# Retention's output and the second layer's routing in one block instead of two

## The chip, the cores and the metric

The kernel is one program on 1 core of a Trainium2 chip. The metric is device time in microseconds, from the program's start to its end. Lower is better.

## What is computed

A stack of two layers works on x, 4 batches of 512 tokens with 512 features (2048 tokens, 16 tiles of 128). All is in float32. The first layer is a cross attention with quantised operands and a mixture of 64 experts. The second, where the change lies, is a retention and a mixture of 16 experts:

```python
# retention, on the normalised x (4 heads of 128)
A = jnp.maximum(jnp.abs(masked.sum(axis=0)), 1.0)
O = jnp.einsum('hst,bthe->bshe', A, V).reshape(b, s, dim)
Y = (O - mu) / jnp.sqrt(var + GN_EPS) * gn_gamma + gn_beta
W = jax.nn.relu(x @ wg_w)
return W * Y @ wo_w                      # added to x
# routing and experts, on the x normalised anew
scores = jax.nn.sigmoid(x @ router_w.T)
_, topk_idx = jax.lax.top_k(scores + e_bias[None, :], 4)
topk_w = topk_w / (topk_w.sum(axis=-1, keepdims=True) + 1e-20)
routed = sum over the 16 experts of combine * (silu(x @ g) * (x @ u)) @ d
shared = jax.nn.silu(x @ shared_gate_w.T) * (x @ shared_up_w.T) @ shared_down_w.T
return routed + shared                   # added to x
```

## The kernel before

x stays in SBUF as 16 tiles of 128 tokens (x_res). Each stage is a block of five instruction streams, one for each engine: sync (SP, it issues DMAs), gpsimd (POOL), scalar (ACT), vector (DVE) and tensor (PE). A stream is in program order, and streams wait for each other through counting semaphores. A block ends when all of its streams have ended. No planner is at work: the order in each stream is written out by hand.

After the first layer come, in this order, a layernorm block, the retention's heads (`retention_heads`, which leaves O in rt_o), `retention_out`, `route1` and `expert_tiles1`.

**`retention_out`** goes over the 16 tiles n. PE takes three float32r passes for the gate x @ wg (high and low halves of the operands, line 2199, 12 matmuls into bank n % 2), two tiles ahead. It turns the product W * Y (wy) with four transposes (line 2214) into bank 2 or 3, and multiplies by wo with 12 more matmuls into bank 4 or 5. ACT rounds xn (line 2108) and the turned tile (line 2119) to their high parts. DVE subtracts for the low parts (lines 2151 and 2156), forms wy (line 2176) and adds the product to x (line 2161). Ahead of that, DVE measures each batch of four tiles of O (line 2131), takes the inverse root from ACT's square root, and centres (line 2146); POOL then scales by gamma and beta (lines 2094 and 2096). The measuring of batch b+1 stands at the first tile of batch b, the centring two tiles at a time at its third and fourth.

**`route1`** does, for each batch of four tiles: DVE measures x (line 1187) and normalises (line 1203) into four tiles of rows; SP stores them to DRAM; PE turns them (line 1078) and scores them against the router (line 1086); ACT copies the turned tiles (line 1151) and applies the sigmoid (line 1156); DVE ranks the scores (from line 1213), makes the choices and counts them (to line 1237); PE places the tokens with two small matmuls (lines 1111 and 1112); DVE weighs (from line 1245) and finds slots (to line 1274); POOL scatters list entries, 16 indirect DMAs a batch (line 1065). At the end `place_tiles` computes a table of 79 expert tiles on DVE (from line 1280).

Between those steps stand pieces of the shared expert, in units of two tiles. A unit has four pieces: two gate pieces (line 582), each with a silu on ACT (line 599) and a multiply on DVE (line 609), and two down pieces (line 591), each with an addition to x on DVE (line 614). Six pieces stand in each batch's stretch, and the last eight behind them. Gate pieces use banks 5 and 6, down pieces 7 and 6. SP loads the router, the shared weights and all 16 experts' gate weights (768 KB each, `preload`, line 1642) at the start, then stores rows and, once the shared expert is added, x.

```python
for b in range(B):
    for p in range(SPACING):
        piece(b * SPACING + p)
        if p == 0 and b:
            choose_rest(b)
        if p == 3:
            place_batch(b)
        if p == 4 and b + 1 < B:
            turn_first(b + 1)
```

**`expert_tiles1`** then goes over the 79 expert tiles: gathering rows (line 1719), gate matmuls (line 1767), down matmuls (line 1789), adding to the output (line 1733).

Buffers: `Retention` held its arrays in two scopes, and xnT existed twice, once for each block. `Experts1`'s gate weights took their place only after the retention.

Of the kernel before, what the change touches and what calls it, by code (L numbers as in the profile page):

```python
# [5 lines left out]
F32 = mybir.dt.float32  # L6
# [8 lines left out]
P = 128  # L15
B = 4
# [523 lines left out]
class Shared:  # L540
# [25 lines left out]

    def tensor(self, pe, u, piece, xT, xT_in, arrived):

        nc, bank, n = self.nc, self.pg.bank, self.n
        if piece < n:  # L570
            c, (o, w) = piece, self.parts[piece]
            if c == 0:
                pe.wait_ge(xT_in, arrived)
            elif c == 1:
                pe.wait_ge(self.summed, 2 * u + 1)
            else:
                pe.wait_ge(self.multiplied, u * n + c - 1)
            if w < P:
                pe.sem_inc(self.waited, 1)
            for half in range(2):  # L580
                for k in range(KC):
                    last = nc.tensor.matmul(bank[5 + c % 2][0:w, half * UNIT:(half + 1) * UNIT],  # L582
# [3 lines left out]
        else:  # L586
            t = piece - n
            if t == 0:
                pe.wait_ge(self.multiplied, u * n + n)
            for c, (o, w) in enumerate(self.parts):  # L590
                last = nc.tensor.matmul(bank[7 - t][:], self.hT[0:w, c, t * P:(t + 1) * P], self.down[0:w, c, :],  # L591
                                        start=(c == 0), stop=(c == n - 1))
            last.then_inc(self.downed, 1)

    def scalar(self, act, u, piece):
        if piece < self.n:
            w = self.parts[piece][1]
            act.wait_ge(self.gated, u * self.n + piece + 1)
            self.nc.scalar.activation(self.silu[0:w, piece % 2, :], self.pg.bank[5 + piece % 2][0:w, 0:UNIT],
                                      ACT.Silu).then_inc(self.silued, 1)  # L600

    def vector(self, v, u, piece):
        nc, bank, x = self.nc, self.pg.bank, self.pg.x
        if piece < self.n:
            w = self.parts[piece][1]
            v.wait_ge(self.silued, u * self.n + piece + 1)
            if piece == 0:
                v.wait_ge(self.downed, 2 * u + 1)
            nc.vector.tensor_tensor(self.hT[0:w, piece, :], self.silu[0:w, piece % 2, :],  # L609
                                    bank[5 + piece % 2][0:w, UNIT:2 * UNIT], ALU.mult).then_inc(self.multiplied, 1)  # L610
        else:
            t = piece - self.n
            v.wait_ge(self.downed, 2 * u + t + 2)
            nc.vector.tensor_tensor(x[:, 2 * u + t, :], x[:, 2 * u + t, :], bank[7 - t][:],  # L614
# [354 lines left out]
def route1(pg, shared, experts):  # L969

    nc, x, bank, dram = pg.nc, pg.x, pg.bank, pg.dram
    E, K = E1, K1
    PIECES = shared.n + 2
    with ExitStack() as ctx:
        def sb(n, shape, dt=F32):  # L980
            return pg.sb(ctx, "r1_" + n, shape, dt)

        xnT = sb("xnT", [P, KC, T])
        xh = sb("normed", [P, TB, D])
        router = sb("router", [P, KC, E])
        bias = sb("bias", [P, E])
        stats = sb("stats", [P, TB, 6])
        mv = sb("mv", [P, NT, 2])
        var = sb("var", [P, NT])
        sd = sb("sd", [P, NT])  # L990
        rs = sb("rs", [P, NT])
        tmp = sb("tmp", [P, NT])
        scores = sb("scores", [P, 2, TB, E])
        value = sb("value", [P, TB, E])
        top = sb("top", [P, TB, 8])
        top_at = sb("top_at", [P, TB, 8], U32)
        at = sb("at", [P, TB, 8])
        chosen = sb("chosen", [P, TB, K, E], BF16)
        work = sb("work", [P, TB, K, E])
        of_choice = sb("of_choice", [P, TB, K, E])  # L1000
        share = sb("share", [P, TB, K])
        count = sb("count", [P, TB, E])
        mask = sb("mask", [P, TB, E], BF16)
        before = sb("before", [P, TB + 1, E], BF16)
        slot = sb("slot", [P, TB, K])
        total = sb("total", [P, TB])
        slots = sb("slots", [P, NT, K], I32)
        entries = sb("entries", [P, NT, K, 2], I32)
        ends = sb("ends", [P, 2, E])
        ends_i = sb("ends_i", [P, E], I32)  # L1010
        after = sb("after", [P, N_TILES1, E])
        te = sb("te", [P, N_TILES1])
        begin = sb("begin", [P, N_TILES1])
        first = sb("first", [P, N_TILES1])
# [1323 lines left out]
```

## Time and profile before

| | us |
|---|---|
| median of 3 runs | 1618.55 |
| the runs | 1615.84, 1618.55, 1619.39 |
| the profiled execution's own time | 1614.28 |
| its span | 1612.3 |
| PE busy | 1337.8 (83%) |
| DVE busy | 512.1 (32%) |
| ACT busy | 396.4 (25%) |
| POOL busy | 645.6 (40%) |

The span is cut into stretches, in microseconds from its start. PEclk is the granted TensorE clock as a share of the full one. PE is TensorE's matmuls, PEld its weight loads, SPq the issue of DMAs by SP. In a timeline, a bracket at a row's end gives the idle time of the engine before it and what ended it. L1767 is line 1767 of the kernel. A row's names are output<-inputs, and "x8" counts instructions; a float32 matmul counts as two.

### The profile page before, as it was taken

How to read it: one execution, taken by the hardware profiler on the slowest of the kernel's cores; microseconds unless marked ns; L12 is line 12 of the kernel's file. 1: busy time of each engine (PE TensorE's matmuls, PEld its weight loads, DVE VectorE, ACT ScalarE, POOL GpSimd, SP SyncE). 2: the span in 40 equal slices, each digit the busy share in tenths (PEclk: the TensorE clock that was granted, in tenths of full speed). 3: DMA queues.
4: the chain of work that ended last, by engine and by line, in shares of the span. 5: the costliest groups of instructions: out<-in, count | busy, mean ns of one | idle time of the engine just before them, and what ended most of it. 6: DMA issues, size and time to landing. Idle time of an engine off the chain costs nothing. (4 is left out here: it accounts for less than half of the span.)

```text
span 1612.3 us, 18901 instructions
## 1 busy us (share of the span) xinstructions
PE 1337.8 (83%) x5772; PEld 817.6 (51%) x5775; DVE 512.1 (32%) x1357; ACT 396.4 (25%) x673; POOL 645.6 (40%) x607
## 2 busy tenths in 40 slices
PE   0158999499999989985389989788858999999997
PEld 0136676255454554552354467656534555555553
DVE  7875764011111111110631277446611111111111
ACT  3642331011111111110342211123102333333332
POOL 4230577423233332331531054116723555555553
PEclk9677999799999999998699999889979999999999
DMA  9037420179999999992813000375157665555644
GB/s 364 26 139 288 160 80 1 30 284 379 359 380 367 364 368 367 366 364 65 313 53 157 13 0 1 129 287 75 39 145 145 95 106 101 95 99 94 114 72 59
DMA packets 92607, 279.87 MB, mean 174 GB/s; under 512 B 26956, under 2 KB 29516, under 8 KB 78432
## 3 DMA queue, kind: packets, MB, share of 16 engines
q1 hardware_dynamic: 62032, 224.46, 38.2%
q0 software_dynamic: 30496, 54.43, 18.8%
q8 instruction: 41, 0.67, 0.2%
q14 instruction: 38, 0.31, 0.1%
HBM read 228.37 MB, written 54.74 MB: 176 GB/s over the span
## 5 line engine op out<-in xcount | busy, mean ns | idle before, releaser
L1767 PE MATMUL bank<-e_gate_up,x_res 128*128 x632 | 220.1, 492 | 2.8 <-ACT x_res L1815 2.8
L1733 POOL DMA_INDIRECT out<-x_res,e_entries x79 | 124.4, 1574 | 178.8 <-ACT x_res L1827 96.9
L1540 PE MATMUL bank<-e_gate_up,e_xT 128*64 128x352 f32 x1024 | 159.9, 464 | 0.7 <-ACT e_xT L1582 0.7
L582 PE MATMUL bank<-r_xnT,s_gate_up 128*128 128x256 f32 (+2 forms) x640 | 152.3, 397 | 7.4 <-DVE x_res L614 7.4
L1789 PE MATMUL bank<-e_down,x_res 96*128 x316 | 150.9, 600 | 8.4 <-SPq L1709 6.6
L1767 PEld LDWEIGHTS bank<-e_gate_up,x_res 128*128 128x128 f32 x632 | 115.0, 192 | 67.9 <-issue 6.1
L1495 POOL DMA_INDIRECT total<-e_y,e_targets x64 | 91.9, 1435 | 143.4 <-ACT e_y L1591 133.7
L582 PEld LDWEIGHTS bank<-r_xnT,s_gate_up 128*128 128x128 f32 (+2 forms) x640 | 115.6, 184 | 39.9 <-issue 12.2
L591 PE MATMUL bank<-s_down,s_hT 128*128 128x512 f32 (+2 forms) x256 | 122.1, 618 | 10.2 <-DVE s_hT L609 10.2
L707 POOL DMA_INDIRECT list<-r_entries,r_slots x96 | 94.7, 986 | 88.5 <-DVE r_entries L930 60.5
L1540 PEld LDWEIGHTS bank<-e_gate_up,e_xT 128*64 128x64 f32 x1024 | 81.6, 138 | 81.4 <-issue 50.7
L1614 DVE TENSOR_TENSOR e_h<-e_silu,bank 128x352 f32<-128x352 f32 x32 | 16.7, 521 | 288.9 <-ACT e_silu L1586 288.9
L1065 POOL DMA_INDIRECT list<-r_entries,r_slots x64 | 63.8, 996 | 96.2 <-DVE r_slots L1274 77.6
L1719 POOL DMA_INDIRECT x_res<-rows,e_entries x79 | 82.5, 1044 | 47.3 <-issue 22.1
L1845 DVE TENSOR_TENSOR x_res<-x_res,bank 128x192 f32<-128x192 f32 x79 | 28.0, 354 | 217.7 <-ACT x_res L1821 217.7
L582 PE MATMUL bank<-e_s_xT,s_gate_up 128*128 128x256 f32 (+1 forms) x384 | 88.9, 384 | 0.0
L1559 PE MATMUL bank<-e_down,e_hT 128*64 128x512 f32 x256 | 62.0, 603 | 29.7 <-DVE e_hT L1620 23.9
L591 PEld LDWEIGHTS bank<-s_down,s_hT 128*128 128x128 f32 (+2 forms) x256 | 45.9, 192 | 73.9 <-issue 60.5
L582 PEld LDWEIGHTS bank<-e_s_xT,s_gate_up 128*128 128x128 f32 (+1 forms) x384 | 67.9, 181 | 23.7 <-issue 11.8
L1827 ACT ACTIVATE x_res<-bank,e_entries 128x512 f32<-128x512 f32 x79 | 54.3, 688 | 102.1 <-PE bank L1789 97.2
L1789 PEld LDWEIGHTS bank<-e_down,x_res 96*128 96x128 f32 x316 | 54.2, 191 | 48.2 <-issue 47.9
L1851 DVE COPY x_res<-bank 96x256 f32<-96x256 f32 x79 | 33.2, 421 | 139.3 <-PE bank L1777 139.3
(278 smaller groups left out, 1845.1 us busy)
## 6 DMA issues: line engine op xcount, KB each, us to landing
e_gate_up<-in_gate_up SPq DMA_DIRECT2D x64, 1408.0 KB, 9.9
e_down<-in_down SPq DMA_DIRECT2D x32, 1024.0 KB, 13.3
e_down_rest<-in_down_rest SPq DMA_DIRECT2D x32, 384.0 KB, 16.9
e_gate_up<-in_gate_up SPq DMA_DIRECT2D x16, 768.0 KB, 18.1
total<-xa_zeros SPq DMA_DIRECT2D x32, 256.0 KB, 3.1
rows<-r_normed SPq DMA_DIRECT2D x32, 256.0 KB, 4.0
e_down<-in_down SPq DMA_DIRECT2D x16, 384.0 KB, 14.5
x_res<-in_x SPq DMA_DIRECT2D x4, 1024.0 KB, 8.9
```

What stands on the lines that cost most here:

```text
L582: last = nc.tensor.matmul(bank[5 + c % 2][0:w, half * UNIT:(half + 1) * UNIT], self.gate_up[:, k, half * self.width + o:half * self.width ...
L591: last = nc.tensor.matmul(bank[7 - t][:], self.hT[0:w, c, t * P:(t + 1) * P], self.down[0:w, c, :], start=(c == 0), stop=(c == n - 1))
L707: nc.gpsimd.indirect_dma_start(out=dram["list0"], out_offset=bass.IndirectOffsetOnAxis(ap=slots[:, n, k:k + 1], axis=0), in_=entries[:, n, ...
L1065: nc.gpsimd.indirect_dma_start(out=dram["list1"], out_offset=bass.IndirectOffsetOnAxis(ap=slots[:, n, k:k + 1], axis=0), in_=entries[:, n, ...
L1495: nc.gpsimd.indirect_dma_start(out=dram[f"total0_{e}"], out_offset=bass.IndirectOffsetOnAxis(ap=targets[i][:, e:e + 1], axis=0), in_=y[i][ ...
L1540: last = nc.tensor.matmul(bank[half][r, 0:W], xT[:, k, r], gate_up[:, i, e, k, half * W:(half + 1) * W], start=(k == 0), stop=(k == KC - 1))
L1559: last = nc.tensor.matmul(bank[4][r, :], hT[0:w, c, r], rhs, start=(c == 0), stop=(c == len(parts) - 1))
L1719: nc.gpsimd.indirect_dma_start(out=rows[j % ROWS], out_offset=None, in_=dram["rows"], in_offset=bass.IndirectOffsetOnAxis(ap=entries[:, j, ...
L1733: nc.gpsimd.indirect_dma_start(out=total, out_offset=bass.IndirectOffsetOnAxis(ap=entries[:, j, 0:1], axis=0), in_=y[j % 2], in_offset=Non ...
L1767: last = nc.tensor.matmul(bank[j % 2][:, 0:2 * W], xT[j % 2][:, k, :], gate_up[:, bass.ds(e * (KC * 2 * W) + k * 2 * W, 2 * W)], start=(k ...
L1789: last = nc.tensor.matmul(bank[6 + j % 2][:], hT[0:w, c, :], down[:, bass.ds(e * (NP * D) + c * D, D)], start=(c == 0), stop=(c == NP - 1))
L1827: nc.scalar.activation(y[j % 2], bank[6 + j % 2][:], ACT.Copy, scale=entries[:, j, 1:2].bitcast(F32)).then_inc(y_ready, 1)
```

## The change

`retention_out` and `route1` become one function with one block, `retention_out_and_route1`. There, batch b-1 is measured, normalised, turned and scored while the tiles of batch b are multiplied, and batch b-2 is ranked and placed. Shared pieces 0 to 7 stand at the ends of tiles 8 to 15, the other 24 behind the loop. The product uses bank 3 and the turned tile bank 2 alone, the routing's turned tiles bank 7, the scores bank 4. Shared units 0 and 1 (`lean`) use bank 5 for all four pieces, the later ones banks 5 and 6. The buffers of `Retention` are allocated and freed before the gate weights are, so that both share addresses: an expert's weights may be loaded when three tiles of O have been used. Weights 0 to 4 are loaded so, each behind a wait, and 5 to 15 after the last product's addition. The functions called (`rank`, `choose`, `count_choices`, `weigh`, `find_slots`, `place_tiles`) keep their instructions.

```diff
 class Shared:
+        self.lean = (0, 2)[layer]
+    def banks(self, u):
+        if self.layer == 0:
+            return (5, 6), (7, 6)
+        return ((5, 5), (5, 5)) if u < self.lean else ((5, 6), (5, 6))
...
             if c == 0:
                 pe.wait_ge(xT_in, arrived)
+                if self.layer and u:
+                    pe.wait_ge(self.summed, 2 * u + 1 if u <= self.lean else 2 * u)
+            elif c == 1 and lean:
+                pe.wait_ge(self.multiplied, u * n + 1)
...
             if t == 0:
                 pe.wait_ge(self.multiplied, u * n + n)
+            elif lean:
+                pe.wait_ge(self.summed, 2 * u + 2)
...
-def retention_out(pg, ctx, heads):
-def route1(pg, shared, experts):
+def retention_out_and_route1(pg, heads, experts, shared):
+    WOVEN = 2
+    EARLY = NT // 3
...
+            @block.sync
+            def _(sp):
...
+                def load_expert(e):
+                    if e < EARLY:
+                        sp.wait_ge(wy_ready, 3 * e + 3)
+                    experts.load(sp, e)
+                load_expert(0)
+                load_expert(1)
+                store_rows(0)
+                load_expert(2)
+                store_rows(1)
+                load_expert(3)
+                store_x(range(2))
+                store_rows(2)
+                load_expert(4)
+                sp.wait_ge(added, NT)
+                for e in range(EARLY, E):
+                    load_expert(e)
+                store_rows(3)
+                store_x(range(2, NT))
...
+            @block.scalar
+            def _(act):
...
+                for n in range(3):
+                    round_xn(n)
+                root_o(0)
+                for n in range(NT):
+                    b, i = divmod(n, TB)
+                    act.wait_ge(wy_turned, n + 1)
+                    if n >= 2:
+                        act.wait_ge(product, n - 1)
+                    nc.scalar.copy(wyT_high[:, n % 2], columns(2)).then_inc(wyT_high_ready, 1)
+                    if n + 3 < NT:
+                        round_xn(n + 3)
+                    if b >= 1 and i == 0:
+                        root_x(b - 1)
+                    if b >= 1 and i >= 2:
+                        copy_xT(TB * (b - 1) + 2 * (i - 2), 7)
+                        copy_xT(TB * (b - 1) + 2 * (i - 2) + 1, 7)
+                    if b >= 2 and i == 0:
+                        take_logits(b - 2)
+                    if woven_piece(n - 1):
+                        piece(woven_piece(n - 1))
...
+            @block.vector
+            def _(v):
...
+                for n in range(3):
+                    rest_xn(n)
+                measure_o(0)
+                centre_o(0)
+                weigh_y(0)
+                for n in range(NT):
+                    b, i = divmod(n, TB)
+                    if n:
+                        add(n - 1)
+                        measure_x(n - 1)
+                    rest_wyT(n)
+                    if n + 1 < NT:
+                        weigh_y(n + 1)
+                    if n + 3 < NT:
+                        rest_xn(n + 3)
+                    if n in (0, 2, 6):
+                        measure_o((0, 2, 6).index(n) + 1)
+                    if n in (1, 3, 7):
+                        centre_o((1, 3, 7).index(n) + 1)
...
+                    if b >= 1 and i == 0:
+                        vary(b - 1)
+                    if b >= 2 and i == 0:
+                        rank_and_choose(b - 2)
+                    if b >= 1 and i == 1:
+                        normalise(b - 1)
+                    if b >= 2 and i == 2:
+                        slots_of(b - 2)
+                    if n > WOVEN * TB:
+                        piece(woven_piece(n - 1))
+                g = WOVEN * PIECES
+                add(NT - 1)
+                measure_x(NT - 1)
+                vary(B - 1)
+                piece(g - 1)
+                rank_and_choose(B - 2)
+                normalise(B - 1)
+                piece(g)
+                slots_of(B - 2)
+                piece(g + 1)
+                piece(g + 2)
+                rank_and_choose(B - 1)
+                piece(g + 3)
+                piece(g + 4)
+                weigh(B - 1)
+                piece(g + 5)
+                weigh_places(B - 1)
+                find_slots(B - 1)
+                piece(g + 6)
+                place_tiles()
+                for g in range(g + 7, UNITS * PIECES):
+                    piece(g)
...
+            @block.tensor
+            def _(pe):
...
+                for n in range(NT):
+                    b, i = divmod(n, TB)
+                    routes = b >= 1 and i >= 2
+                    pair = TB * (b - 1) + 2 * (i - 2)
+                    turn_wy(n)
+                    if routes:
+                        turn(pair, 7)
+                    if n + 2 < NT:
+                        gate(n + 2)
+                    if routes:
+                        choose(pair)
+                        turn(pair + 1, 7)
+                    multiply(n)
+                    if routes:
+                        choose(pair + 1)
+                    if b >= 2 and i == 1:
+                        place_batch(b - 2)
+                    if woven_piece(n) is not None:
+                        piece(woven_piece(n))
+                g = WOVEN * PIECES
+                piece(g)
+                place_batch(B - 2)
+                piece(g + 1)
+                for i in range(TB):
+                    turn(NT - TB + i, LAST_TURNS[i])
+                piece(g + 2)
+                for i in range(TB):
+                    choose(NT - TB + i)
+                piece(g + 3)
+                piece(g + 4)
+                piece(g + 5)
+                place_batch(B - 1)
...
+                for g in range(g + 6, UNITS * PIECES):
+                    piece(g)
```

On POOL the block first scales the 16 tiles of O and then scatters the lists, batch by batch. `woven_piece(n)` is n - 8 from tile 8 on.

## Rows read from the trace of the kernel before

**Rows 1.** The page's chain of waits that ended last, shares by line.

```profile
PE bank L1767 12%; PE bank L1789 8%; PE bank L1755 2%; PE bank L1777 1%; SPq L1698 1%; SPq L1704 1%; SPq L1697 0%; DMA out<-x_res,e_entries 0%; POOL out L1733 0%; ACT x_res L1827 0%; DVE x_res L1851 0%; POOLq L1729 0%; SPq L1709 0%; POOLq L1733 0%; ACTq L1826 0%
```

**Rows 2.** Busy time by stretch: two blocks, then two stretches of low clock.

```profile
core 0: us, PE busy (x) PEld busy (x) DVE busy (x) ACT busy (x) POOL busy (x), PEclk, DMA share, GB/s
920.70:1031.70 111.00, 100.25 (x448) 80.04 (x448) 73.70 (x140) 17.44 (x34) 44.99 (x32) 0.97 0.02 5
1031.70:1181.30 149.60, 120.77 (x521) 84.62 (x521) 82.33 (x357) 34.76 (x54) 63.77 (x64) 0.87 0.48 147
1037.80:1052.20 14.40, 14.34 (x58) 12.72 (x59) 3.92 (x34) 5.14 (x7) 0.00 (x0) 0.51 1.02 405
1096.20:1103.70 7.50, 7.45 (x16) 4.01 (x17) 5.88 (x26) 1.17 (x2) 4.54 (x5) 0.54 0.89 61
```

**Rows 3.** Timeline of PE in the first block: start, length, line, names, idle before.

```profile
945.95 0.60 PE L2214 MATMUL bank<-const,ro_wy 128*128 128x128 f32 x4
...
949.15 1.07 PE L2199 MATMUL bank<-rt_wo_high,ro_wyT_high 128*128 128x512 f32 x4
...
951.87 0.60 PE L2214 MATMUL bank<-const,ro_wy 128*128 128x128 f32 x4
...
965.91 0.66 PE L2214 MATMUL bank<-const,ro_wy 128*128 128x128 f32 x4 [1.80 <-DVE ro_wy L2176]
```

**Rows 4.** Timeline of PE in the second block, same columns.

```profile
1037.86 1.94 PE L1078 MATMUL bank<-const,r_normed 128*128 128x128 f32 x8 [6.29 <-DVE r_normed L1203]
...
1096.25 3.69 PE L591 MATMUL bank<-s_down,s_hT 96*128 96x512 f32 x4 [2.94 <-DVE s_hT L609]
...
1130.71 1.07 PE L1078 MATMUL bank<-const,r_normed 128*128 128x128 f32 x8
...
1133.34 1.86 PE L1086 MATMUL bank<-r_router,r_xnT 128*128 128x16 f32 x16
...
1144.83 3.70 PE L591 MATMUL bank<-s_down,s_hT 96*128 96x512 f32 x8 [0.85 <-DVE s_hT L609]
...
1156.36 3.70 PE L591 MATMUL bank<-s_down,s_hT 96*128 96x512 f32 x8 [0.92 <-DVE s_hT L609]
...
1170.94 5.61 PE L582 MATMUL bank<-r_xnT,s_gate_up 128*96 128x256 f32 x16 [7.42 <-DVE x_res L614]
```

**Rows 5.** Timeline of DVE in the first block.

```profile
925.79 3.84 DVE L2146 TENSOR_SCALAR rt_o<-rt_o,ro_mv,ro_rs 128x512 f32<-128x512 f32 x4
...
933.87 2.46 DVE L2131 BATCH_NORM_STATS2 ro_stats<-rt_o 128x6 f32<-128x512 f32 x4
...
949.33 1.77 DVE L2151 TENSOR_TENSOR ro_xn_low<-xnT,ro_xn_high 128x512 fp32r<-128x512 f32 x1
```

**Rows 6.** Timeline of DVE in the second block.

```profile
1071.54 2.38 DVE L1203 TENSOR_SCALAR r_normed<-x_res,r_mv,r_rs 128x512 f32<-128x512 f32 x4 [6.15 <-DMA rows<-r_normed]
...
1135.48 0.22 DVE L1213 TENSOR_TENSOR r_value<-r_scores,r_bias 128x64 f32<-128x64 f32 x1 [1.26 <-ACT r_scores L1156]
...
1139.73 0.77 DVE L1237 TENSOR_TENSOR r_before<-r_before,r_mask 128x16 bf16<-128x16 bf16 x4
...
1144.70 0.62 DVE L1245 TENSOR_TENSOR r_of_choice<-r_chosen,r_scores 128x64 f32<-128x64 bf16 x4
...
1150.08 0.17 DVE L1274 CAST r_slots<-r_slot 128x16 int32<-128x16 f32 x1
...
1156.23 0.16 DVE L1280 TENSOR_SCALAR r_ends<-bank 128x16 f32<-128x16 f32 x1
...
1169.52 1.27 DVE L614 TENSOR_TENSOR x_res<-x_res,bank 128x512 f32<-128x512 f32 x2
```

**Rows 7.** Timeline of ACT in the second block, at a sigmoid.

```profile
1111.41 1.28 ACT L1156 ACT_TABLE_LOAD   x1
1112.70 0.22 ACT L1156 ACTIVATE r_scores<-bank 128x64 f32<-128x64 f32 x1
```

**Rows 8.** Groups by line, for the first and the second block: POOL.

```profile
L2094 POOL TENSOR_TENSOR rt_o<-rt_o,ro_gamma 128x512 f32<-128x512 f32 x16 | 22.4, 1398 | 69.7 <-DVE rt_o L2146 69.7
...
L1065 POOL DMA_INDIRECT list<-r_entries,r_slots x64 | 63.8, 996 | 96.2 <-DVE r_slots L1274 77.6 <-issue 18.6
```

More of the change, by code:

```diff
@@ L581, in tensor @@
                 for k in range(KC):
-                    last = nc.tensor.matmul(bank[5 + c % 2][0:w, half * UNIT:(half + 1) * UNIT],
+                    last = nc.tensor.matmul(bank[gate_bank[c % 2]][0:w, half * UNIT:(half + 1) * UNIT],
                                             self.gate_up[:, k, half * self.width + o:half * self.width + o + w], xT[:, k, :],
@@ L598, in scalar @@
             act.wait_ge(self.gated, u * self.n + piece + 1)
-            self.nc.scalar.activation(self.silu[0:w, piece % 2, :], self.pg.bank[5 + piece % 2][0:w, 0:UNIT],
+            self.nc.scalar.activation(self.silu[0:w, piece % 2, :], self.pg.bank[self.banks(u)[0][piece % 2]][0:w, 0:UNIT],
                                       ACT.Silu).then_inc(self.silued, 1)
@@ L609, in vector @@
             nc.vector.tensor_tensor(self.hT[0:w, piece, :], self.silu[0:w, piece % 2, :],
-                                    bank[5 + piece % 2][0:w, UNIT:2 * UNIT], ALU.mult).then_inc(self.multiplied, 1)
+                                    bank[self.banks(u)[0][piece % 2]][0:w, UNIT:2 * UNIT], ALU.mult).then_inc(self.multiplied, 1)
         else:
@@ L1637, in __init__, with load @@
         self.gate_up_in = pg.sem("e1_gate_up_in")
-    def preload(self, sp):
-        for e in range(E1):
-            sp.dma_start(self.gate_up[:, e, :], self.dram["gate_up1"][e].rearrange("p k n -> p (k n)")
-                         ).then_inc(self.gate_up_in, 16)
+    def load(self, sp, e):
+        sp.dma_start(self.gate_up[:, e, :], self.dram["gate_up1"][e].rearrange("p k n -> p (k n)")
+                     ).then_inc(self.gate_up_in, 16)
 def expert_tiles1(pg, weights, total):
@@ L1888, in load_values, with retention_and_route1 @@
         sp.dma_start(self.vals[h % 2][:], self.pg.dram["vals"][h - HV]).then_inc(self.vals_in[h % 2], 16)
-def retention(pg):
-    with ExitStack() as outer:
-        with ExitStack() as ctx:
-            heads = Retention(pg, outer, ctx)
-            layernorm(pg, "ln1", routed=[pg.dram[f"total0_{e}"] for e in range(2)],
-                      first=[w[:].bitcast(F32) for w in heads.wg], spare=heads.o,
-                      heads=heads)
-            retention_heads(pg, ctx, heads)
-        with ExitStack() as ctx:
-            retention_out(pg, ctx, heads)
+def retention_and_route1(pg, heads, experts):
+    with ExitStack() as ctx:
+        heads.hold(ctx)
+        layernorm(pg, "ln1", routed=[pg.dram[f"total0_{e}"] for e in range(2)],
+                  first=[w[:].bitcast(F32) for w in heads.wg], spare=heads.o, heads=heads)
+        retention_heads(pg, ctx, heads)
+    with ExitStack() as ctx:
+        retention_out_and_route1(pg, heads, experts, Shared(pg, ctx, 1))
 def retention_heads(pg, ctx, heads):
@@ L1916, in retention_heads @@
     ones = sb("ones", [P, P])
-    later = sb("later", [P, TB - 2, B * HD])
+    later = heads.later
     projected = pg.sem("rt_projected")
@@ L2241, in build @@
         pg.clear_semaphores()
-        with ExitStack() as scope:
-            pg.hold_xnT(scope, "xnT1")
-            retention(pg)
         with ExitStack() as weights:
+            with ExitStack() as given:
+                heads = Retention(pg, given)
             experts = Experts1(pg, weights)
             with ExitStack() as scope:
-                route1(pg, Shared(pg, scope, 1), experts)
+                pg.hold_xnT(scope, "xnT1")
+                retention_and_route1(pg, heads, experts)
             expert_tiles1(pg, experts, dram["out"])
```

898 lines of the change are left out of this document (402 added, 496 removed).

## The prediction

> **What bounds the kernel now.** I began with the chain that ended last. It runs through the tiles of the last stage, lines 1767 and 1789 on PE [rows 1], which the change does not touch: its start moves with whatever stands ahead of it. So the question is when the routing ends. Then the busy time by stretch, cut at the two blocks that become one [rows 2]. In the first (retention's output) PE works 100.3 of 111.0 us. In the second (routing and shared expert) it works 120.8 of 149.6 us, at a mean granted clock of 0.87, so part of that busy time is slow too. Together they last 260.6 us, 920.7 to 1181.3.
>
> The timeline of PE gives the work at the upper clock level (1.0, 2.4 GHz). One output tile takes 5.92 us from turn to turn: 3.20 to the product (turn, then gate of tile n+2), 2.72 for the product [rows 3]. In the second block a tile's turn costs 0.45 and its choice of experts 0.85 (the rows of 1.07 and 1.86 are two tiles each, less a lap of 0.16). A shared unit takes 11.53 from start to start: two down pieces 1.77 each, two gate pieces 3.5 each, a wait of 0.92 [rows 4]. Sixteen tiles: 16 x (5.92 + 0.45 + 0.85) = 115.5. Sixteen gate and sixteen down pieces: 84.3. The work is 200 us; 61 of the 260.6 are waits and half clock. The rows name the largest: 6.29 before the first turn, 2.94 at a down piece, 7.42 behind the tile table [rows 4], and 6.15 in which DVE waits for a store of rows [rows 6].
>
> **The change, part by part.** Removed: the block boundary; the measuring of the first batch with nothing on PE; the rows' stores behind sixteen weight loads (five now go early, each when its three tiles of o are used, eleven after the last addition, when rows 0 to 11 are stored). The 0.51 clock from 1037.8 to 1052.2 [rows 2] goes with the first gap, since the output's matmuls run there. Nothing is computed less. New: DVE carries both jobs in one order, and banks 2 (turned tile) and 3 (product) are single, so each tile's step must be laid out.
>
> DVE's step n: add n-1, measure it, low part of the turned tile, weigh n+1, low part of xn. Each is 0.6 to 0.65 (two adds in 1.27 [rows 6]), 3.2 in all, or 4.3 where POOL scales at that time (a low part of xn 1.77 [rows 5]). The product of n starts 2.1 after DVE begins step n, or 3.2 after PE begins its own, whichever is later. So PE's step is 5.92 unless DVE begins over 1.1 late; then it ends 4.8 after DVE's begin. The extras on DVE: measuring a batch of o 2.46 and small links, 3.4; centring it 1.0 for the root's five links and 2.0 to 3.84 [rows 5]; normalising x 1.0 and 2.0 to 2.38; rank, choose and count 4.3 (1135.48 to 1140.50 less an add); weights and slots at most 4.35 (1144.70 to 1150.25 less two adds), 3.75 without the wait for PE in it, which I take, as places are ready early here [rows 6].
>
> **Steps 0 to 7.** The start stays: the first turn moves up 0.7, as one low part goes ahead of POOL's work, and ends the slow first step at 938.9. Then, with T PE's begin, D DVE's (D grows by 3.2 or 4.3 and the extra):
> n=1: T 938.9, D 938.9, centring (3.4);
> n=2: 944.8 and 946.4, measuring, POOL busy;
> n=3: 951.2 and 954.0, centring;
> n=4: 958.8 and 961.6, entries and variance 1.8, POOL busy;
> n=5: 966.4 and 967.7, normalising;
> n=6: 972.5 and 974.1, measuring; PE now also turns and chooses two tiles, 2.6 more, and has slack;
> n=7: 981.0; n=8: 989.5.
> DVE is the bound from 2 to 5 and costs PE 0.5, 1.7, 1.7 and 0.2.
>
> **Steps 8 to 15.** Each ends with a shared piece on PE, and a piece needs DVE's part of the one before, which stands last in DVE's step (the first two units share one bank). The low part ends 1.95 after T (turn, copy, subtraction), DVE's step at T + 3.2 + extra + piece, PE's product at T + 5.92, or T + 8.5 with two tiles turned.
> n=8: DVE after the variance waits for the root, a table load of 1.28 [rows 7] and the sigmoid; its rank ends at 1000.5. PE: piece 0, T = 998.9.
> n=9: normalising; piece 1 waits 1.7. T = 1010.6.
> n=10, 11: 8.5 + 1.75 each, the slots hidden. T = 1031.1.
> n=12: 3.2 + variance 0.6 + root 0.3 + load and sigmoid 1.5 + rank 4.3 + add 0.6 = 10.5 against 5.9, a stall of **4.6**. The gap of 2.94 was followed by 7.5 us at a clock of 0.54 [rows 2, 4]; I charge 2.5. With piece 4, T = 1047.5.
> n=13: 6.0 + 3.5, T = 1057.0. n=14 and 15 have no gate but wait for copies: 6.8 + 1.75 each. The loop ends at 1074.1.
> On ScalarE every switch among square root, sigmoid and silu shows such a load [rows 7], and two of about ten are on my path, 2.6 us.
> The Trainium skill, ScalarE: Activation LUTs, section "Table sets: the hidden batching unit", says to batch calls by set; this order does the contrary, and by that rule all ten would be paid.
>
> **The tail.** Piece 8 follows an add; then DVE ranks batch 2, normalises batch 3 and finds slots, and piece 10 waits 2.3. Four turns, four choices, rank of batch 3, which lets piece 13 begin at 1097.3. Piece 14 is added by 1104.3. The tile table takes DVE 13.3 (1156.23 to 1169.52 [rows 6]). PE has pieces 15 and 16, 5.2 us, and piece 17 must wait: 9.3, against 7.42 before, and runs slow, 5.5 [rows 4]. That ends at 1123.7; left are 4.5 and three units of 11.53: **1162.8**, against 1181.3.
>
> Other queues. POOL scales sixteen tiles at about 2.9 each, done by 1000, and then scatters sixteen times a batch at 1.3, 20.6 us [rows 8]. The last batch ends near 1128, hidden by the shared pieces behind; without that cover it would set the block's end. SP: its eleven late loads go at 1073. Sixteen kept the rows' store until 1071.5 [rows 6], under 40 us from the block's begin, so eleven end by 1101, and rows 12 to 15 behind them are awaited at the block's end alone. SP's waits for wy ahead of five loads hold up stores of rows; each is met a tile or two earlier than the rows are ready: nothing. The stage from 1181.3 on stays.
>
> Sum: **-18.5 us**. The profiled execution took 1614.3 (span 1612.3), so 1595.8 in its terms; the median of the three runs is 1618.55, 4.3 above it. Forecast: **1600**.
>
> Costs not seen: the slow time after a stall, nothing (a gap of 1.80 left the clock at 1.0 [rows 3]) to 7.2 (half of the 14.4 us row [rows 2]); 2.5 is nearest the 2.94 gap. DVE beside POOL: with all low parts and centrings at the upper value the loop's first half ends some 4 us later, at the lower 4 earlier.
>
> **Rivals.** (a) The clock stays half after the stall at n=12 as long as in the 14.4 us row, and again after the tail's stall and small matmuls: 4.7 + 7.2 more, 1612. For: small matmuls filled that row. Against: the stretch after 1096.2 recovered in 7.5.
> (b) DVE keeps pace better than laid out: 4.1 in steps 2 to 5, 1.7, 4.6, 2.5 and 2.3 go, 1585. Against: its order is fixed, each length a row's.
> (c) Slower: from piece 4 to piece 13 the waits recur so often that PE never regains the upper level. That is 48 us of matmuls, doubled, less 12 of waits it swallows: +36, so 1636. It beats the gain from 30 us of such work on. For: DVE's waits and half clock stand together in the second block. Against: the first block, with waits at each fourth tile, kept 0.97 [rows 2].
> (d) No net gain: the loop grows by all that the second block loses, since DVE was 73.7 busy of 111.0 already [rows 2]: 1618. Against: DVE's 156 us of both blocks fit in 242.
> (e) Every table load is on the path: eight more at 1.28, 1610. Against: a load is issued before its instruction's wait, often in idle time.
>
> **Chances.** Forecast 0.55 (1594 to 1607), (a) 0.13, (b) 0.13, (c) 0.09, (d) 0.04, (e) 0.06. A measurement can tell about 0.2%, 3.2 us, from no change. Forecast, (a), (b) and (e) lie below 1615.3: faster 0.87; (d) is same, 0.04; (c) slower, 0.09. The range 1588 to 1613 takes in the forecast, (a), (e) and about half of (b): 0.8.
>
> **What would show it.** Right: step 8 begins near 990; PE idle 4 to 5 us in step 12, released by DVE's addition; no gap over 3 us before a turn; one of 9 to 10 us behind the tile table; 242 us for the merged block. Wrong: a granted clock under 0.9 over the loop; PE waiting over 2 us at most tiles for wy or its low part; scatters or stores at the block's end.

## The result and the profile after

After the change the kernel takes 1608.95 us (median of 20 runs, 1600.04 to 1616.16), against 1615.92 before (20 runs, 1606.49 to 1624.19): a ratio of 0.9956, with a 95% interval of 0.9938 to 0.9973. That is 7 us less. The forecast was 18.5 us less, 1600 in all: the direction came, and well under half of the gain. The profiled execution took 1607.51 (span 1605.3), against 1614.28 (span 1612.3).

The chain that ended last still runs through the tiles of the last stage, which now stand at other line numbers (compare [rows 1]):

```profile
PE bank L1393 12%; PE bank L1415 8%; PE bank L1381 2%; PE bank L1403 1%; SPq L1324 1%; SPq L1330 1%; SPq L1323 0%; DMA out<-x_res,e_entries 0%; POOL out L1359 0%; ACT x_res L1453 0%; DVE x_res L1477 0%; POOLq L1355 0%; SPq L1335 0%; POOLq L1359 0%; ACTq L1452 0%
```

So the time went, or came, ahead of that stage. From here on I measure the merged block from PE's first gate matmul to the end of its last down piece. It is 253.8 us (920.94 to 1174.69), and was 260.4. The loop over the tiles, with its last shared piece, ends 158.6 us behind the block's start (at 1079.5); the tail of shared pieces takes 95.2. These two stretches, to 0.2 us, and one inside the tail (the answer to the two low-clock stretches of [rows 2]), as busy time by stretch:

```profile
core 0: us, PE busy (x) PEld busy (x) DVE busy (x) ACT busy (x) POOL busy (x), PEclk, DMA share, GB/s
920.90:1079.30 158.40, 141.20 (x676) 111.71 (x676) 118.07 (x326) 35.11 (x64) 68.19 (x56) 0.95 0.19 60
1079.30:1174.70 95.40, 78.23 (x294) 50.80 (x293) 42.42 (x168) 10.83 (x21) 39.53 (x40) 0.87 0.53 135
1091.80:1105.00 13.20, 13.14 (x40) 9.29 (x41) 3.57 (x24) 1.84 (x3) 9.76 (x10) 0.53 1.02 253
```

The loop keeps a granted clock of 0.95. In the tail 13.2 us run at 0.53, with PE busy all that time. The timeline of PE in the loop (start, length, line, names, count, idle time before and its releaser):

```profile
963.78 1.21 PE L2171 MATMUL bank<-rt_wo_high,ro_wyT_high 128*128 128x512 f32 x4 [1.68 <-DVE ro_wyT_low L1947]
...
972.91 1.97 PE L2171 MATMUL bank<-rt_wo_high,ro_wyT_high 128*128 128x512 f32 x4 [2.87 <-DVE ro_wyT_low L1947]
974.67 1.91 PE L2171 MATMUL bank<-rt_wo_high,ro_wyT_low 128*128 128x512 f32 x4
976.38 1.13 PE L2171 MATMUL bank<-rt_wo_low,ro_wyT_high 128*128 128x512 f32 x4
977.35 0.60 PE L2186 MATMUL bank<-const,rt_w 128*128 128x128 f32 x4
...
1012.48 3.67 PE L595 MATMUL bank<-xnT,s_gate_up 128*96 128x256 f32 x16 [1.36 <-DVE s_hT L624]
...
1047.01 5.91 PE L595 MATMUL bank<-xnT,s_gate_up 128*96 128x256 f32 x16 [4.38 <-issue]
```

Tile 4's product waits 1.68 and tile 5's 2.87; the first eight matmuls behind that wait take 1.97 and 1.91, against 1.08 otherwise, and the clock is back for the last four. The 4.38 at 1047.01 is the stall of step 12, and the piece behind it takes 5.91, against 3.66. The profile puts the end of the stall to "issue"; the piece behind it needs the bank that DVE's part of the piece before frees. And in the tail:

```profile
1088.15 1.91 PE L2201 MATMUL bank<-const,r_normed 128*128 128x128 f32 x16
1091.86 3.16 PE L606 MATMUL bank<-s_down,s_hT 96*128 96x512 f32 x4 [1.80 <-DVE s_hT L624]
1094.81 6.85 PE L2215 MATMUL bank<-r_router,xnT 128*128 128x16 f32 x32
1101.49 3.76 PE L606 MATMUL bank<-s_down,s_hT 96*128 96x512 f32 x4
1105.05 7.64 PE L595 MATMUL bank<-xnT,s_gate_up 128*96 128x256 f32 x32
...
1130.18 5.29 PE L595 MATMUL bank<-xnT,s_gate_up 128*96 128x256 f32 x16 [9.43 <-DVE x_res L629]
1136.40 3.70 PE L606 MATMUL bank<-s_down,s_hT 96*128 96x512 f32 x8 [0.92 <-DVE s_hT L624]
...
1170.99 3.70 PE L606 MATMUL bank<-s_down,s_hT 96*128 96x512 f32 x8 [0.92 <-DVE s_hT L624]
```

The sixteen turns at 1088.15 are still at the upper level. After a wait of 1.80 the down piece, the four choices of experts (6.85) and the next down piece (3.76) are slow. At the upper level the same rows, with the gate pieces behind them, take 1.98, 3.64, 1.96 and 7.4 (the kernel with one copy, below). From the first down piece to the next unit's (1113.60) it is 21.7 us here and 15.5 there, so the slow stretch costs 6.3. The gap of 9.43 is the tile table.

**Forecast and measured, step by step** (us; T is the begin of PE's part of step n, the forecast's own clock):

| | forecast | measured | difference |
|---|---|---|---|
| T, n = 1 | 938.9 | 938.6 | -0.3 |
| T, n = 5 | 966.4 | 966.7 | +0.3 |
| T, n = 6 | 972.5 | 977.4 | **+4.9** |
| T, n = 9 | 998.9 | 1003.8 | +4.9 |
| T, n = 12 | 1031.1 | 1036.6 | +5.5 |
| stall in step 12 | 4.6 | 4.4 | |
| end of the loop | 1074.1 | 1079.5 | +5.4 |
| gap behind the table | 9.3 | 9.4 | |
| end of the last down piece | 1162.8 | 1174.7 | **+11.9** |

Two places hold the whole miss: one step of the loop, and the stretch of low clock in the tail.

### The profile page after: what moved, and what is told of

It reads as the page before. It is cut to its first block and busy times, and to the rows that moved or that the text cites. A ratio compares the mean times of both kernels' runs of the same rounds, so it can differ in the third digit from the quotient of the medians.

```text
span 1605.3 us, 18911 instructions
## 1 busy us (share of the span) xinstructions
PE 1334.0 (83%) x5775; PEld 816.3 (51%) x5775; DVE 517.4 (32%) x1357; ACT 390.2 (24%) x669; POOL 644.3 (40%) x607
## 5 line engine op out<-in xcount | busy, mean ns | idle before, releaser
L595 PE MATMUL bank<-r_xnT,s_gate_up 128*128 128x256 f32 (+1 forms) x384 | 89.3, 391 | 0.6 <-DMA s_down<-in_shared_down 0.6
L595 PEld LDWEIGHTS bank<-r_xnT,s_gate_up 128*128 128x128 f32 (+1 forms) x384 | 71.0, 188 | 16.3 <-issue 2.3
## 6 DMA issues: line engine op xcount, KB each, us to landing
e_down<-in_down SPq DMA_DIRECT2D x32, 1024.0 KB, 13.2
```

Source lines behind the costliest of these rows:

```text
L595: last = nc.tensor.matmul(bank[gate_bank[c % 2]][0:w, half * UNIT:(half + 1) * UNIT], self.gate_up[:, k, half * self.width + o:half * self ...
```

## The experiments

A program's stages ahead of this block and behind it differ by up to 9 us between single profiles (here the block starts at 917.9 to 927.4; from its end to the span's end it is 430.3 to 434.7 in the kernels of the table). One time of one run can't show what a step of 4 us is worth. So I compare the block's own length, in us from its first gate matmul; the last column has the whole time of the same execution, for completeness.

| kernel | loop ends | last down ends | tail | its time |
|---|---|---|---|---|
| before | | 260.4 | | 1614.28 |
| after | 159.4 | 253.8 | 94.4 | 1607.51 |
| entries two steps later | 155.2 | 250.0 | 94.8 | 1613.14 |
| entries in one copy | 153.7 | 242.7 | 89.0 | 1601.95 |
| slots behind a piece | 160.0 | 247.5 | 87.5 | 1606.58 |
| choices apart | 159.5 | 256.5 | 97.0 | 1612.98 |
| sigmoid ahead of root | 153.5 | 242.6 | 89.1 | 1596.69 |
| table split | 160.1 | 243.3 | 83.2 | 1601.45 |
| pieces behind the loop | | 264.1 | | 1617.37 |
| all that helped | 149.9 | 226.1 | 76.2 | 1580.76 |
| after, once more | 159.5 | 254.0 | 94.5 | 1609.77 |

(Here the loop's end is the start of piece 8, about 1 us behind the end of the piece before it.)

### What cost the loop 5 us

In step 4 DVE fills the list entries: sixteen copies of 128x4, each with a column of a constant. The timeline of DVE, and under it that of POOL, which scales the third batch of O at the time; the last row of DVE's fence gives the shortest, the median and the longest of the sixteen in ns:

```profile
964.85 1.25 DVE L2131 CAST r_entries<-const 128x4 int32<-128x4 f32 x1
...
966.01 4.45 DVE L2131 CAST r_entries<-const 128x4 int32<-128x4 f32 x15
970.38 0.37 DVE L1963 BATCH_NORM_AGGREGATE r_mv<-r_stats 128x2 f32<-128x6 f32 x4
...
972.18 0.67 DVE L1947 TENSOR_TENSOR ro_wyT_low<-bank,ro_wyT_high 128x512 fp32r<-128x512 f32 x1
...
L2131 DVE CAST r_entries<-const x16: 156/157/1260, 964.8 to 970.3; 128x4 int32<-128x4 f32 x16
```

```profile
964.25 1.82 POOL L1825 TENSOR_TENSOR rt_o<-rt_o,ro_gamma 128x512 f32<-128x512 f32 x1
966.15 1.30 POOL L1827 TENSOR_TENSOR rt_o<-rt_o,ro_beta 128x512 f32<-128x512 f32 x1
967.42 1.28 POOL L1825 TENSOR_TENSOR rt_o<-rt_o,ro_gamma 128x512 f32<-128x512 f32 x1
968.78 1.31 POOL L1827 TENSOR_TENSOR rt_o<-rt_o,ro_beta 128x512 f32<-128x512 f32 x1
```

The copies take from 964.85 to 970.4. In before the same sixteen took 1.2 us, with nothing on POOL (DVE again):

```profile
1039.01 0.16 DVE L1325 CAST r_entries<-const 128x4 int32<-128x4 f32 x1
...
1039.08 1.15 DVE L1325 CAST r_entries<-const 128x4 int32<-128x4 f32 x15
```

Alone, each copy takes 0.16, and the next begins 0.07 behind it. Beside POOL twelve of the sixteen still take 0.16; the other four take 1.25 to 1.26. These four end at 966.10, 967.48, 968.73 and 970.11, each 0.03 behind the end of one of POOL's four instructions (966.07, 967.46, 968.70, 970.08). So the copies are not slowed one by one: a copy that meets an instruction of POOL stands until that instruction is over, a few pass before the next begins, and four such stands make the 5.5 us. The low part of tile 5's product comes at 972.18, and PE's 2.87 follows. The Trainium skill, GPSIMD Engine Reference, section "1. Specifications", says that GpSimd (POOL) shares its SBUF interfaces with VectorE, with contention for VectorE instructions in a 2-port perf mode or with two SBUF inputs. The trace shows the contention, at 1.25 against 0.16; whether these copies, of one input, run in such a mode no run here shows.

**The entries two steps later**, where POOL stands still:

```diff
+                    if n == 6:
+                        nc.vector.memset(before[:, TB, :], 0.0)
+                        for t in range(NT):
+                            nc.vector.tensor_copy(entries[:, t, :, 0], pg.const[:, C_TOK + t:C_TOK + t + 1].to_broadcast([P, K]))
                     if n in (0, 2, 6):
                         measure_o((0, 2, 6).index(n) + 1)
...
-                    if n == 4:
-                        nc.vector.memset(before[:, TB, :], 0.0)
-                        for t in range(NT):
-                            nc.vector.tensor_copy(entries[:, t, :, 0], pg.const[:, C_TOK + t:C_TOK + t + 1].to_broadcast([P, K]))
```

> The sixteen small copies of token numbers and the memset move from tile 4's step, where POOL scales, to tile 6's, where POOL is idle and PE has two turns and two choices more to do. Theory (POOL beside DVE stretches them from 1.2 to 5.7 us, the wait of 2.87 us and about 2 us of half clock at tile 5 follow): the copies take 1.2 us again, PE's wait at tile 5's product is under 0.5 us, its matmuls there run at clock 1.0, and the loop's end (start of piece 8, 1080.3) comes 4 to 5 us earlier; whole program about 1604. Rival (their number costs, not POOL): the copies still take over 4 us at their new place, and the wait moves to tile 7; end within 1 us of before. Rival (DVE is the bound anyway up to tile 8): the copies are short but the loop's end moves by less than 2 us.

Measured: step 6 begins at 51.7 instead of 56.4, there is no wait at tile 5's product, and the loop ends 4.2 earlier. The kernel's one time, 1613.14, does not show it, as its block began 6.4 us later than that of after and 2.7 more passed behind it, in stages that the edit does not touch. The theory holds for the block.

**One copy instead of sixteen**, at the old place:

```diff
-                        for t in range(NT):
-                            nc.vector.tensor_copy(entries[:, t, :, 0], pg.const[:, C_TOK + t:C_TOK + t + 1].to_broadcast([P, K]))
+                        nc.vector.tensor_copy(entries[:, :, :, 0],
+                                              pg.const[:, C_TOK:C_TOK + NT].unsqueeze(2).to_broadcast([P, NT, K]))
```

> The sixteen copies of four elements each become one copy of 16 x 4 elements, left at tile 4's step, beside POOL. Theory (each small copy waits for its turn beside POOL): the one copy takes under 1.5 us, the wait at tile 5 falls from 2.87 to under 0.6 us, no half clock there, loop's end 4 to 5 us earlier, about 1604. Rival (POOL stretches by the element, or the step is late for another reason): the copy takes over 3 us or the wait stays above 2 us, end unchanged within 1 us.

The timeline of DVE:

```profile
968.95 1.27 DVE L2130 CAST r_entries<-const 128x64 int32<-128x64 f32 x1
```

The one copy takes 1.27 beside the same work of POOL: it too stands until POOL's instruction ends (970.17), but it meets one of them and not four. Step 6 begins at 51.4, and the loop ends 5.7 earlier. What costs is how many of POOL's instructions the row of copies meets. The tail was 5.4 shorter too, which the edit does not explain; see the clock below. One run: 1601.95.

### What cost the tail 7 us

Theory A: the slow stretch hangs on the wait of 1.80 ahead of the down piece. Theory B: the 32 small matmuls of the four choices keep the clock down.

**The slots one piece later on DVE**, so that PE need not wait:

```diff
                 piece(g)
-                slots_of(B - 2)
                 piece(g + 1)
+                slots_of(B - 2)
                 piece(g + 2)
```

> DVE's multiply for piece 9 goes ahead of the slots of batch 2 in the tail, so that PE's gap of 1.80 us before the first down piece of the tail goes. Theory A (the gap set off the half clock of 1091.8 to 1105): the gap is under 0.3 us and the down piece, four choices and down piece run at 1.0, 1.75 + 3.4 + 1.75 instead of 13.2 us; 1.8 + 6 us earlier, about 1601. Theory B (the small matmuls alone, eight turns' halves and four choices with little in them, let the clock fall): the gap goes, but the choices still run at about half clock, 5 to 6.8 us; gain 2 to 4 us.

The timeline of PE in its tail:

```profile
1095.88 3.64 PE L2215 MATMUL bank<-r_router,xnT 128*128 128x16 f32 x32
1099.38 2.99 PE L606 MATMUL bank<-s_down,s_hT 96*128 96x512 f32 x4
1102.16 7.78 PE L595 MATMUL bank<-xnT,s_gate_up 128*96 128x256 f32 x32
```

The wait is gone, and the choices run in 3.64. The clock falls only in the down piece behind them (2.99) and the gate pieces (7.78). The tail is 6.9 shorter: 1.8 of wait and some 5 of slow matmuls.

**The choices in two halves**, with a down piece of large matmuls between them:

```diff
-                for i in range(TB):
+                for i in range(2):
                     choose(NT - TB + i)
                 piece(g + 3)
+                for i in range(2, TB):
+                    choose(NT - TB + i)
```

> The four choices of the last batch stand two ahead of and two behind the down piece 11; the gap of 1.80 us before them stays. Theory A (the gap sets off the half clock, which then lasts about 13 us whatever follows): granted clock in the 13 us after the gap stays about 0.53, the end does not move by more than 1 us. Theory B (small matmuls in a row keep it low): with a down piece between them the clock is back by the second pair, the choices take under 5.5 us in all instead of 6.85, and the end comes 1 to 4 us earlier.

The down pieces took 2.96 and 3.76, the halves 3.44 and 3.43, the gates 9.63: all slow, and the tail 2.6 longer, where theory A had forecast a move of 1 at most. A down piece among the choices does not bring the clock back, so theory B falls in the form above. That does not clear the small matmuls: in the kernel with the slots behind, and in the one with all that helped (below), there is no wait, the 32 choices run in 3.64, and the clock falls right behind them (2.99 and 2.73 for a down piece of 1.96). A is half right: without the wait most of the slow time goes. But the wait alone does not decide. With the same wait of 1.79, the kernel with one copy shows no slow matmul (PE):

```profile
1090.51 1.98 PE L606 MATMUL bank<-s_down,s_hT 96*128 96x512 f32 x4 [1.79 <-DVE s_hT L624]
1092.33 3.64 PE L2215 MATMUL bank<-r_router,xnT 128*128 128x16 f32 x32
1095.82 1.96 PE L606 MATMUL bank<-s_down,s_hT 96*128 96x512 f32 x4
```

**After, unchanged, once more**, to see whether the slow stretch is the kernel's or one execution's:

> The changed kernel as it is, profiled once more. The block from its first matmul to its last took 253.8 us, of which the tail (from piece 8) 94.4 with 13.2 us at clock 0.53 in it; two kernels with the same tail and the same gap of 1.80 us took 89.0 and 89.1 with no half clock. Theory (whether the clock falls at that gap differs from execution to execution): the loop's end is again at 159 to 160 us, and the tail is either near 94.4 or near 89.1. Rival (a cause in the changed kernel's own order): 94 to 95 again, and 253.5 to 254.5 in all.

Measured: 2.84, 6.85, 3.76 and 7.95 for the same four rows, block 254.0. It recurs. Seven profiles have that wait at 1.79 to 1.81. Slow matmuls followed in five (after, entries later, choices apart, table split, after again) and not in two (one copy, sigmoid first). They also followed a wait of 1.54 in the kernel with the pieces behind the loop. What sets the two apart I can't say: both reach the tail some 6 us earlier, but the kernel with the entries later reaches it 4 earlier and is slow. This stays open.

### The table loads in steps 8 and 12

The timeline of ACT in step 12. The load for the square root is over before the variance comes (1040.23); the one for the sigmoid is not, and DVE's ranking waits for it:

```profile
1038.32 1.28 ACT L1842 ACT_TABLE_LOAD   x1
1040.23 0.20 ACT L1842 ACTIVATE r_sd<-r_var 128x4 f32<-128x4 f32 x1 [0.63 <-DVE r_var L1966]
1040.45 1.28 ACT L1861 ACT_TABLE_LOAD   x1
1041.75 0.22 ACT L1861 ACTIVATE r_scores<-bank 128x64 f32<-128x64 f32 x1
```

**The sigmoid ahead of the root**: its input is ready earlier.

```diff
+                    if b >= 2 and i == 0:
+                        take_logits(b - 2)
                     if b >= 1 and i == 0:
                         root_x(b - 1)
...
-                    if b >= 2 and i == 0:
-                        take_logits(b - 2)
```

> On ScalarE, at the first tile of a batch, the sigmoid of the batch before last goes ahead of the square root, so that its table load no longer stands between DVE's variance and DVE's rank. Theory (the load and the sigmoid are 1.8 of the 4.38 us for which PE waits in tile 12's step, and 1.9 us of tile 8's): DVE's rank begins within 0.2 us of its variance in both steps; PE's gap in tile 12's step falls to about 2.6 us, the two small ones of tile 9's step (0.90 and 1.36) nearly go, and half clock after tile 12's gap is shorter or gone; the loop's end comes 3 to 6 us earlier, measured from the block's first matmul (159.4 now). Rival (the square root's own load, now second, delays the normalising instead): gap at tile 12 smaller but the waits of tile 13 grow by the same; end within 1 us.

The timeline of PE, first in step 12, then in the tail:

```profile
1043.03 3.66 PE L595 MATMUL bank<-xnT,s_gate_up 128*96 128x256 f32 x16 [2.61 <-issue]
...
1085.59 1.98 PE L606 MATMUL bank<-s_down,s_hT 96*128 96x512 f32 x4 [1.80 <-DVE s_hT L624]
1087.41 3.64 PE L2215 MATMUL bank<-r_router,xnT 128*128 128x16 f32 x32
```

The stall of step 12 is 2.61 instead of 4.38, and the piece behind it runs in 3.66 instead of 5.91, at full clock. Of the waits of step 9 (0.90 and 1.36) one of 0.93 is left. The loop ends 5.9 earlier: 1.6 from step 9, 4.1 from step 12, and 0.2 that was there at step 6 already, ahead of the edit. There was one load more in the loop (9 instead of 8). The Trainium skill, ScalarE: Activation LUTs, section "Table sets: the hidden batching unit", has the rule to batch calls by set, so as to load less often. Here what counted was which load lay behind the last operand. The tail was again without its slow stretch, 5.3 shorter. One run: 1596.69.

### The table and the pieces

**The table in five parts** (`place_tiles` becomes a generator with four yields), each part behind a piece, while PE computes the next:

```diff
-                place_tiles()
+                table = place_tiles()
                 for g in range(g + 7, UNITS * PIECES):
                     piece(g)
+                    if g % PIECES in (0, PIECES - 1):
+                        next(table, None)
```

> The tile table, 13.3 us of DVE in a row, is cut into five parts of 2 to 3.5 us that stand between DVE's parts of the shared pieces (after the multiply for the first gate piece and after the second addition of each unit). Theory (PE's gap of 9.43 us and the slow piece behind it come from this row alone): no gap over 2 us there, gate pieces at 3.5 us, tail (from piece 8 to the last down piece, 94.4 us now) shorter by 10 to 12 us, whole program about 1596. Rival (the parts delay DVE's multiplies in each unit instead): the 9.43 goes but each of the last four units takes 13 instead of 11.53 us; gain 4 to 6 us.

Measured: no gap of 9.43, and a unit takes 11.53 to 11.60. The tail is 11.2 shorter: the gap, and 1.7 for the slow piece behind it. One run: 1601.45.

**The same split in the kernel before**: is this a gain that the merge made possible?

```diff
+                table = place_tiles()
                 for g in range(B * SPACING, UNITS * PIECES):
                     piece(g)
-                    if g == B * SPACING + 1:
-                        place_tiles()
+                    if g - B * SPACING in (0, 1, 3, 4, 5):
+                        next(table, None)
```

> The kernel before the change, with only its tile table cut into five parts between DVE's parts of the shared pieces 24 to 29. Theory (PE's wait of 7.42 us behind the table and the slow piece after it are on the path before the change as well): no gap over 2 us there, the two blocks 8 to 10 us shorter (260.4 from first to last matmul now), ratio about 0.994: more from this one edit than the whole change gave. Rival (the scatters or the stores at the end take over the block's end): the gap goes, but the block's end moves by less than 4 us.

The timelines of PE, POOL and SP's queue in it:

```profile
1173.06 3.70 PE L591 MATMUL bank<-s_down,s_hT 96*128 96x512 f32 x8 [0.99 <-DVE s_hT L609]
1194.87 1.11 PE L1760 MATMUL bank<-const,x_res 128*128 128x128 f32 x4 [18.11 <-DMA x_res<-rows,e_entries]
```

```profile
1178.60 0.97 POOL L1065 DMA_INDIRECT list<-r_entries,r_slots  x1 [0.30 <-issue]
```

```profile
1188.65 8.03 SPq L1703 DMA_DIRECT2D e_entries<-list  x8
```

PE's last down piece ends at 252.1 instead of 260.4, yet the time did not move: 1616.57 (10 runs) against 1614.88 (13), ratio 1.001, interval 0.9987 to 1.0033. PE then idles 18.11 where before it idled 10.40. In the eleven other profiles the next stage reads the lists 4.2 behind the last down piece; here it is 11.8. The stores of x are not what held it: they had landed at 1181.6, 7.1 earlier, against 1.5 in before. The last scatter of the lists ends at 1179.6, and 9.1 later the next stage reads the lists (1188.65, which is 264.0 from the block's start, against 264.7 in before). In before the last scatter is issued at 1171.92; with the same 9.1 behind it that gives 1182.0, and the lists are read at 1185.42. So at most 3.4 us were there to be had, and the split put the scatters 2.7 later. They stood just behind PE as the next bound. What passes between their landing (1181.9) and 1188.65 the trace does not show. In after the last one is issued at 1135.58, 39 us before PE is done.

**The shared pieces 0 to 7 behind the loop**, which undoes the weave alone (the x stores of the first tiles move to the end with them):

```diff
         def woven_piece(n):
-            return n - WOVEN * TB if n >= WOVEN * TB else None
+            return None
```

> The eight shared pieces that stand in the steps of tiles 8 to 15 go behind the loop, ahead of the other 24; all else stays. Theory (the pieces in the loop fill waits that DVE makes anyway: with them gone PE waits in steps 9 to 15 for DVE's low parts instead): the loop's end comes 21 to 26 us earlier from the block's first matmul, but the tail grows by 27 to 30, as the two units on one bank wait for DVE at each piece; the block is 3 to 8 us longer. Rival (the pieces cost the loop more than their own 21 us, since each waits for DVE's part of the one before): loop 28 us or more shorter, block shorter by 2 us or more.

The block is 10.3 longer than in after, more than expected, and 3.7 longer than in before. DVE's waits show on PE: 4.33 at tile 9's product, with half clock behind it, and 2.60 at tile 13. The timeline of PE has the first:

```profile
1004.91 2.08 PE L2170 MATMUL bank<-rt_wo_high,ro_wyT_high 128*128 128x512 f32 x4 [4.33 <-DVE ro_wyT_low L1947]
```

The eight pieces in a row then wait 0.8 to 1.0 each for DVE. So the weave is worth some 10 us, half clock included, more than the whole change gained.

### All that helped

The entries late and in one copy, the slots behind, the sigmoid first and the table split, in one kernel.

> The moves of the other kernels together: one copy of the token numbers, in tile 6's step; the sigmoid ahead of the square root; the slots behind piece 9's multiply; the tile table in five parts. If the costs are as measured one by one (5 for the copies, 3 to 6 for the sigmoid, 5 for the tail's gap and half clock, 11 for the table) and independent: block 253.8 less 22 to 27, so 227 to 232 us from its first matmul to its last; whole program 1584 to 1590, a ratio of about 0.983 to the kernel before the change. If they hide behind one another (the clock falls elsewhere): block 233 to 240, ratio 0.987 or more.

Measured: 1581.83 (6 runs, 1579.31 to 1586.23), a little under the forecast, against 1616.36 (11 runs), ratio 0.9791, interval 0.9768 to 0.9814. It beats both kernels: 34.5 us under before, and 27 under the 1608.95 of after. Its block takes 226.1. The loop is 9.5 shorter than in after (the parts alone, one copy and sigmoid first, gave 5.7 and 5.9, and share some slack), the tail 18.2 (6.9 and 11.2 alone). Some 4 us are given back behind the block (434.7 there against 430.6).

## Why the prediction came out as it did

**What held.** The method of laying out each step: up to step 5 the begins are within 0.5 us, from step 6 to step 14 they keep one offset to within 0.6, which means that the pieces' price of 1.75 and 3.5, the ranking in step 12 (stall 4.6 forecast, 4.4 measured) and the half clock behind it (2.5 charged; a piece of 5.91 against 3.66, so 2.25) were sized rightly. The waits for DVE in steps 2 to 4 were right in sum only: 1.2, 1.2 and 2.0, where 0.5, 1.7 and 1.7 were forecast. The gap behind the table, 9.3, was 9.4. The covers held: POOL's scaling was done at 1001.9 (forecast 1000), the eleven late loads of weights were issued from 1077.6 on (forecast 1073) and held nothing up, and the last scatter, later than forecast (1136.6 against 1128), had cover to spare. The next stage came 6.5 us earlier on SP (1178.94 against 1185.42), about what the block gained, and nothing was lost behind it.

**The first step that failed** is "n=4: entries and variance 1.8, POOL busy". I took the copies from a stretch in which POOL did nothing, and charged POOL's presence only to the low part of xn. They took 5.5, not 1.2, which is 4.3 more. Against that, the low part of xn in the same step, charged at 1.77, took 0.68 (it began 0.02 before POOL's instruction did): 1.1 less. DVE was the bound in those steps, so the difference reached PE, and 1.7 of half clock behind the longer wait came on top (1.97 and 1.91 against 1.08 each). 4.3 - 1.1 + 1.7 is the +4.9 at step 6.

**The second** is the slow time behind the tail's wait. The prediction charged 2.5 behind the stall of step 12 and nothing behind the one in the tail. That one was forecast at 2.3, between the 1.80 of [rows 3], which left the clock alone, and the 2.94 of [rows 4], which did not; it was put on the cheap side without a reason. Measured were 6.3, with the wait at 1.80. Rival (a) had 7.2 here, by the wait and the small matmuls together: the size fits, and of the two causes the wait has most of it (without it 1.4 were left, in one profile), though it did not always bring it. Its other half, 4.7 more behind step 12, did not come. So (a) was half true, and its 1612 is nearer to 1608.95 than the forecast is, but only because the loop lost 5 us in another way.

**The other rivals.** (b) fell: DVE kept the waits laid out. (c) fell: the granted clock was back at 1.0 from 1052 to 1091, between the stall of step 12 and the tail's wait. (d) fell, but less clearly than its chance of 0.04 says: 7 of the 18.5 were left. (e) was wrong as a count, since most loads lie in idle time, but right that these loads are worth a look: moving one off the path gave 5.9 in the loop.

**Sum**: -18.5, +5.4 in the loop, +6.5 in the tail, gives -6.6 for the block; the spans differ by 7.0 and the medians by 7.0.

## What to carry to other kernels

Take the duration of an instruction that is moved from a stretch in which the engines beside it do what they will do at the new place: sixteen copies went from 1.2 to 5.5 us because they met four of POOL's instructions there, and as one copy they met one and took 1.27. Where a wait of two or three microseconds is forecast, put a price on the clock behind it each time, with both ends in the range, as it may cost more than the wait. And before splitting a long run of one engine, look at what ends next: the same split was worth 11 us after the merge and nothing before it, since the scatters ended the block.

## What the runs showed of the hardware that I had not expected

A copy of 0.16 us on DVE that met an instruction of POOL ended 0.03 behind it, four times in a row. A wait of 1.80 us on PE was followed by some 13 us at half clock with PE busy all the time (5 of 7 profiles), while one of 2.61 was followed by none, and one of 4.38 by about 4.5 us of it (1047.0 to 1051.5). The length of the wait does not rank them. And a row of 32 small matmuls at the full clock, with no wait ahead of it, was followed by a slow down piece twice (2.99 and 2.73 against 1.96).
